# Attention over 8-wide heads: softmax sums from a ones column beside the values, and a division per query between two transposes

### What does this kernel compute?

```python
def attention(h, mask, wq, wk, wv, wo):          # layers 0 and 1, B=32, T=128, D=128, H=16, DH=8
    q, k, v = (split_heads(h @ w) for w in (wq, wk, wv))      # layer 0: with biases, q and k rotated
    scores = einsum('bhqd,bhkd->bhqk', q, k) / sqrt(8)
    scores = where(mask[:, None, None, :], scores, -inf)
    p = softmax(scores, axis=-1)                              # over the keys
    out = einsum('bhqk,bhkd->bhqd', p, v)
    return merge_heads(out) @ wo                              # added to the residual with its bias
```

### What was edited?

The sum matmuls and their ones block are gone. In each 32-wide padded value block of a head, one column is set to one for good in the setup, so that the weighted product gives 8 value rows and a sum row per head. The heads of a block of four are split over two column blocks of the PSUM bank, two heads in each. ACT copies both column blocks to SBUF (products), PE transposes them into the bank that also takes the maxima and the tokens (turn_products), DVE inverts 16 sums per query and multiplies them into the values by query (divide), PE turns the result back (turn_mixed), and ACT copies it to ot (by_channel). The rows of the output weight are put in the matching order on the host. DVE takes the first half of the tops ahead of divide instead of after it.

```diff
 RUNS = ((0, 0, 3), (0, 1, 2), (0, 2, 1))
 KS = 64
 HJ = H // 2
+SUM_AT = (16, 17, 0, 1)
...
             for p in range(3):
-                nc.gpsimd.memset(m.v_pad[p][:], 0.0)
+                nc.gpsimd.memset(m.v_pad[p][:], 0.0).then_inc(s.zero, 1)
+                pool.wait_ge(s.zero, p + 1)
+                for t in range(QUAD):
+                    at = SUM_AT[t]
+                    nc.gpsimd.memset(m.v_pad[p][:].rearrange("k b (c t) w -> k (b c) t w", t=QUAD)[:, :, t, at:at + 1], 1.0)
...
+            def products(n):
+                act.wait_ge(s.o_mm, n + 1)
+                if n > 0:
+                    act.wait_ge(s.o_turned, n)
+                nc.scalar.copy(o_sb[:], o_ps[:, 0:2 * T].rearrange("p (c t) -> p c t", t=T)).then_inc(s.o_sb, 1)
+
+            def by_channel(n):
+                g, b = n // G, n % G
+                act.wait_ge(s.mixed_turned, n + 1)
+                if b == 0 and g > 1:
+                    act.wait_ge(s.out_mm, g - 1)
+                nc.scalar.copy(ot[g % 2][:, T * b:T * (b + 1)], o_ps[:, 2 * T:3 * T]).then_inc(s.ot, 1)
+
...
                 if not rotate and g + 2 < NG and b == 1:
                     evacuate(g + 2, 0)
                     evacuate(g + 2, 1)
+                if n > 0:
+                    products(n - 1)
                 exps(n, 1)
+                if n > 1:
+                    by_channel(n - 2)
+            products(NB - 1)
+            by_channel(NB - 2)
+            by_channel(NB - 1)
             prepare(nc, m, ACT.Sqrt)
...
             def divide(n):
-                g, b = n // G, n % G
-                dve.wait_ge(s.o_mm, n + 1)
+
+                dve.wait_ge(s.o_turned, n + 1)
+                turned = tr_ps[:, 2 * T:4 * T]
+                sums = bass.AP(turned.tensor, turned.offset + SUM_AT[0],
+                               [list(turned.ap[0]), [T + SUM_AT[2] - SUM_AT[0], 2], [32, NQ], [1, 2]])
+                nc.vector.reciprocal(recip[:].rearrange("p (b c a) -> p b c a", b=2, c=NQ), sums).then_inc(s.recip, 1)
+                dve.wait_ge(s.recip, n + 1)
                 if n > 0:
-                    dve.wait_ge(s.o_free, n)
-                nc.vector.reciprocal(recip[:], o_ps[:, T:2 * T]).then_inc(s.recip, 1)
-                dve.wait_ge(s.recip, n + 1)
-                if b == 0 and g > 1:
-                    dve.wait_ge(s.out_mm, g - 1)
-                nc.vector.tensor_tensor(ot[g % 2][:, T * b:T * (b + 1)], o_ps[:, 0:T], recip[:],
-                                        ALU.mult).then_inc(s.o_free, 1)
+                    dve.wait_ge(s.mixed_turned, n)
+                for b in range(2):
+                    values_in = turned[:, T * b:T * (b + 1)].rearrange("p (c w) -> p c w", w=32)[:, :, 16 * b:16 * (b + 1)]
+                    scale = recip[:, DH * b:DH * (b + 1)].rearrange("p (c a) -> p c a", a=2)
+                    nc.vector.tensor_tensor(
+                        mixed[:, 64 * b:64 * (b + 1)].rearrange("p (c a d) -> p c a d", c=NQ, a=2),
+                        values_in.rearrange("p c (a d) -> p c a d", a=2),
+                        scale.unsqueeze(3).to_broadcast([128, NQ, 2, DH]), ALU.mult).then_inc(s.mixed, 1)
 
...
             for n in range(NB):
                 g, b = n // G, n % G
+                if n + 1 < NB:
+                    tops(n + 1, 0)
                 if n > 1:
                     divide(n - 2)
-                if n + 1 < NB:
-                    tops(n + 1, 0)
                 between(g, b, 0)
                 if n + 1 < NB:
...
                 if n > 0:
                     pe.wait_ge(s.ht, min(n - 1 + AHEAD + 1, NB))
+                if n > 2:
+                    pe.wait_ge(s.mixed, 2 * (n - 2))
                 nc.tensor.transpose(tr_ps[:, 0:T], top[n % 2][:], m.ident[:]).then_inc(s.top_mm, 1)
 
...
             def weighted(n):
+
                 pe.wait_ge(s.t_free, 2 * n + 2)
                 if n > 0:
-                    pe.wait_ge(s.o_free, n)
+                    pe.wait_ge(s.o_sb, n)
+                if n > 1:
+                    pe.wait_ge(s.ot, n - 1)
                 pe.wait_ge(s.v, n // G + 1)
                 for t in range(QUAD):
                     for c in range(NQ):
-                        h = QUAD * c + t
-                        nc.tensor.matmul(o_ps[32 * c:32 * c + 32, 0:T], v_pad[n // G % 3][:, n % G, h, :],
-                                         probs[n % 2][:, T * h:T * (h + 1)], start=t == 0, stop=t == QUAD - 1)
-
-            def sums(n, half):
-                for t in range(2 * half, 2 * half + 2):
-                    for c in range(NQ):
-                        h = QUAD * c + t
-                        last = nc.tensor.matmul(o_ps[32 * c:32 * c + 32, T:2 * T], m.ones8[:, t, :],
-                                                probs[n % 2][:, T * h:T * (h + 1)], start=t == 0, stop=t == QUAD - 1)
-                if half == 1:
-                    last.then_inc(s.o_mm, 1)
+                        h, block_at = QUAD * c + t, T * (t // 2)
+                        last = nc.tensor.matmul(o_ps[32 * c:32 * c + 32, block_at:block_at + T], v_pad[n // G % 3][:, n % G, h, :],
+                                                probs[n % 2][:, T * h:T * (h + 1)], start=t % 2 == 0, stop=t % 2 == 1)
+                last.then_inc(s.o_mm, 1)
+
+            def turn_products(n):
+                pe.wait_ge(s.ht, min(n + 3 + AHEAD, NB))
+                pe.wait_ge(s.top_t, min(n + 3, NB))
+                pe.wait_ge(s.o_sb, n + 1)
+                if n > 0:
+                    pe.wait_ge(s.mixed, 2 * n)
+                for b in range(2):
+                    last = nc.tensor.transpose(tr_ps[:, T * (2 + b):T * (3 + b)], o_sb[:, b, :], m.ident[:])
+                last.then_inc(s.o_turned, 1)
+
+            def turn_mixed(n):
+                pe.wait_ge(s.mixed, 2 * n + 2)
+                pe.wait_ge(s.o_sb, min(n + 2, NB))
+                if n > 0:
+                    pe.wait_ge(s.ot, n)
+                nc.tensor.transpose(o_ps[:, 2 * T:3 * T], mixed[:], m.ident[:]).then_inc(s.mixed_turned, 1)
 
             def project_out(g):
-                pe.wait_ge(s.o_free, G * (g + 1))
+                pe.wait_ge(s.ot, G * (g + 1))
...
                 if b == 3 and g > 0:
                     project_out(g - 1)
+                if n > 1:
+                    turn_products(n - 2)
                 if n > 0:
                     weighted(n - 1)
                 if more:
                     scores(n + 1, 1)
                 scores_by_key(n, 1)
-                if n > 0:
-                    sums(n - 1, 0)
                 if more:
                     turn_tops(n + 1)
-                if n > 0:
-                    sums(n - 1, 1)
+                if n > 1:
+                    turn_mixed(n - 2)
                 if b < 3 and front and (rotate or b != 1):
                     project(g + 2, 2 * b)
+            turn_products(NB - 2)
             weighted(NB - 1)
-            sums(NB - 1, 0)
-            sums(NB - 1, 1)
+            turn_mixed(NB - 2)
+            turn_products(NB - 1)
+            turn_mixed(NB - 1)
             project_out(NG - 1)
...
+    def by_block(w):
+
+        return w.reshape(NQ, 2, 2, DH, w.shape[1]).transpose(1, 0, 2, 3, 4).reshape(w.shape)
```

More of the change, by code:

```diff
@@ L112, in setup @@
         gate_ps = ps("gate_ps")
-        s = sems(ctx, nc, "setup", "cond_in", "mod_in", "x_in0", "x_in1", "x_in2", "x_in3", "rows_in", "mask_in", "w_in", "made", "others", "silu", "mod_mm", "mods",
+        s = sems(ctx, nc, "setup", "cond_in", "mod_in", "x_in0", "x_in1", "x_in2", "x_in3", "rows_in", "mask_in", "w_in", "made", "zero", "others", "silu", "mod_mm", "mods",
                  "tables", "gates", "masks", "bn", "stats", "scratch", "spread", "chain")
@@ L150, in _ @@
             nc.gpsimd.memset(m.same_head[:], 1.0).then_inc(s.made, 1)
-            nc.gpsimd.memset(m.ones8[:], 0.0).then_inc(s.made, 1)
             nc.gpsimd.memset(m.ones64[:], 1.0).then_inc(s.made, 1)
-            pool.wait_ge(s.made, 6)
+            pool.wait_ge(s.made, 5)
             nc.gpsimd.affine_select(out=m.ident[:], in_=m.ident[:], compare_op=ALU.is_equal, fill=0.0, base=0,
@@ L157, in _ @@
             for r in range(2):
-                pool.wait_ge(s.made, 7 + r)
+                pool.wait_ge(s.made, 6 + r)
                 nc.gpsimd.affine_select(out=m.pair_row[DH3 * r:DH3 * (r + 1), :, :], in_=m.pair_row[DH3 * r:DH3 * (r + 1), :, :],
@@ L161, in _ @@
                                         channel_multiplier=1).then_inc(s.made, 1)
-            pool.wait_ge(s.made, 9)
+            pool.wait_ge(s.made, 8)
             nc.gpsimd.affine_select(out=m.same_head[:], in_=m.same_head[:], compare_op=ALU.is_ge, fill=0.0, base=0,
                                     pattern=[[-DH, H], [0, DH]], channel_multiplier=1).then_inc(s.made, 1)
-            for t in range(QUAD):
-                nc.gpsimd.memset(m.ones8[:, t, DH * t:DH * (t + 1)], 1.0).then_inc(s.made, 1)
-            pool.wait_ge(s.made, 14)
```

(13 more changed lines are left out.)

### Where does the old version spend its time?

One profiled execution on the slowest core, in us unless ns is written; L12 is line 12 of the kernel. 1 busy time (PEld: TensorE's weight loads), 2 busy tenths in 40 slices (PEclk: granted clock), 3 DMA queues, 4 the chain that ended last, 5 costly groups with the idle time before them and its releaser, 6 DMA issues. The chain is left out here.

```text
span 1363.2 us, 34914 instructions
## 1 busy us (share of the span) xinstructions
PE 1146.2 (84%) x13802; PEld 806.7 (59%) x13802; DVE 788.4 (58%) x1575; ACT 631.0 (46%) x1081; POOL 286.2 (21%) x307
## 2 busy tenths in 40 slices
PE   2599998698488888699786589999999999998598
PEld 2256656456266666456575456666676666666466
DVE  6478888633267778545387646555555555555322
ACT  2144443354355454343377655555544545453153
POOL 5435432010324240011264300000000000000131
PEclk9799999899689999899897899999999999998799
DMA  7544443000444542000100201111111111111101
GB/s 258 119 86 96 100 103 73 2 0 1 97 92 107 107 107 61 1 1 0 62 2 1 124 17 33 41 37 31 31 38 39 31 31 35 40 33 31 32 24 39
DMA packets 41471, 73.70 MB, mean 54 GB/s; under 512 B 8144, under 2 KB 29072, under 8 KB 37776
## 3 DMA queue, kind: packets, MB, share of 16 engines
q1 hardware_dynamic: 40880, 71.17, 21.3%
q10 hardware_dynamic: 480, 0.96, 0.2%
HBM read 40.59 MB, written 14.73 MB: 41 GB/s over the span
## 5 line engine op out<-in xcount | busy, mean ns | idle before, releaser
L559 DVE TENSOR_REDUCE top<-att_s_ps 128x8 f32<-128x1024 f32 x128 | 156.2, 1221 | 71.0 <-PE att_s_ps L696 71.0
L1712 PE MATMUL att_m_ps<-att_ht,w 128*128 128x256 f32 x512 | 123.7, 396 | 13.0 <-ACT att_ht L1547 13.0
L479 ACT ACTIVATE att_probs<-att_t_ps,all_masked_cols 128x1024 f32<-128x1024 f32 x64 | 71.3, 1114 | 116.7 <-PE att_t_ps L723 116.7
L477 ACT ACTIVATE att_probs<-att_t_ps,all_masked_cols 128x1024 f32<-128x1024 f32 x64 | 71.3, 1114 | 107.1 <-PE att_t_ps L723 107.1
L1712 PEld LDWEIGHTS att_m_ps<-att_ht,w 128*128 128x128 f32 x512 | 91.5, 193 | 37.3 <-ACT att_ht L1547 14.2
L1570 ACT ACTIVATE att_probs<-att_t_ps 128x512 f32<-128x512 f32 x128 | 71.3, 599 | 87.4 <-PE att_t_ps L1756 87.4
L1631 DVE RECIPROCAL att_recip<-att_sum_ps 128x512 f32<-128x512 f32 x32 | 107.3, 3353 | 4.6 <-PE att_sum_ps L1780 2.6
L1554 ACT COPY att_qk<-att_m_ps 128x512 f32<-128x512 f32 x128 | 74.9, 585 | 71.4 <-PE att_m_ps L1712 71.4
L1752 PEld LDWEIGHTS att_t_ps<-att_qk 64*128 64x128 f32 x1024 | 79.3, 190 | 45.9 <-issue 29.9
L1752 PE MATMUL att_t_ps<-att_qk 64*128 64x128 f32 x1024 | 97.1, 308 | 0.4 <-DVE att_top_t L1615 0.4
L1530 POOL TENSOR_TENSOR tokens<-tokens,att_gated_bias 128x256 f32 (+1 forms) x16 | 11.7, 729 | 406.1 <-DVE att_xn L293 406.0
(11 more groups left out here) (231 smaller groups left out, 2288.2 us busy)
## 6 DMA issues: line engine op xcount, KB each, us to landing
att_spread<-att_recip SPq DMA_DIRECT2D x256, 64.0 KB, 2.0
q_scratch<-att_q_parts SPq DMA_DIRECT2D x16, 384.0 KB, 3.3
k_scratch<-att_k_parts SPq DMA_DIRECT2D x16, 384.0 KB, 6.2
q_stack<-q_scratch SPq DMA_DIRECT2D x32, 192.0 KB
k_stack<-k_scratch SPq DMA_DIRECT2D x32, 192.0 KB
q_stack<-q_scratch SPq DMA_DIRECT2D x32, 128.0 KB
k_stack<-k_scratch SPq DMA_DIRECT2D x32, 128.0 KB
gates_l<-gate_scratch SPq DMA_DIRECT2D x1, 4096.0 KB, 12.6
```

The source lines that it names most:

```text
L559: nc.vector.tensor_reduce(top[n % 2][:].rearrange("p (r k) -> p r k", r=2)[:, :, QUAD * half:QUAD * (half + 1)], s_ps[:].rearrange("p (r h ...
L1712: last = nc.tensor.matmul(m_ps[i % 2][:, C * k:C * (k + 1)], m.w3[:, at:at + 128], ht[:], start=True, stop=True)
```

### How fast was the old version?

| quantity | value |
| --- | --- |
| median of 3 runs | 1364.54 us (1363.8 to 1365.25) |
| profiled execution: its own time / span | 1364.92 us / 1363.2 us |
| busy over the span: PE, DVE, ACT, POOL | 1146.2, 788.4, 631.0, 286.2 us |
| 140 to 180 us, attention of layer 0: PE, DVE, ACT busy | 36.60, 33.03, 19.04 us of 40 |
| 220 to 260 us, its end, no projections: PE, DVE, ACT busy | 32.43, 29.90, 17.07 us of 40 |
| 460 to 500 us, attention of layer 1: PE, DVE, ACT busy | 35.86, 30.70, 19.30 us of 40 |
| granted TensorE clock in these three stretches | 1.00, 1.00, 1.00 of full speed |
| tops, first and last start, layers 0 and 1 together | 60.0 and 552.4 us |

### Did it help?

The edit cost 1.4% of the run time.

The changed kernel took 1384.98 us (median of 4 runs, 1383.68 to 1388.78) against 1364.89 us (1363.8 to 1371.35, 4 runs) for the kernel before in the same session: ratio 1.0143, 95% interval 1.0115 to 1.0171, about 20 us slower. The profiled execution of after took 1383.68 us with a span of 1382.0 us, 18.8 us more than the span before.

A forecast was written before the change was run, and what follows sets the result against it. The prediction took the step's loop through TensorE and VectorE, neither full, as the bound. Terms of +17, -4 and +2 us made +15 us, rounded down to +12 us: 1376 us, 8 in 10 between 1350 and 1394 us.

The forecast's parts named there:

- slower at 0.68: Whole kernel: the chance given to its becoming slower by over 0.2% was 0.68.
- a step is a loop through TensorE and VectorE: Each step: neither engine is full; scores, maximum, turn and cast alternate between them, so delaying weighted delays the step.
- the weighted product would start about 1.85 us after the first exponentials: TensorE, steps with a modulate: two transposes wait for modulate, putting weighted up to 0.8 us later than before.
- this costs 0.6 us a step: Steps with a modulate: 0.6 us lost, 0.2 us given back on average, net +0.4 us in 42 steps, +17 us.
- the time given back: Steps ending with a projection: second sums less one transpose save about 0.33 us, 0.2 us on average.
- the 11 other steps of each layer would gain 4 us in all: Steps without modulate: no such wait, shorter division, fewer sums; about -0.2 us each, -4 us.
- the longer tail of each layer costs 2 us: End of each layer: a longer tail adds about 1 us per layer, +2 us in all.
- 3 us more would go to slack that had not been seen: Whole kernel: the sum of +15 us was rounded down to +12 us for unseen slack.
- The strongest way to a faster kernel: TensorE: idle time absorbs the wait, 64 sequences each keep 0.33 us, -21 us, 1343 us; faster by over 0.2%: 0.24.

### Why was the prediction right about the direction and the wait, and what it mis-sized and left out?

The main cause of the measured 20 us is the wait for modulate. The turned products go to the PSUM bank that also takes the transposed tokens, so their two transposes wait until ScalarE has modulated the tokens of the same step, and the weighted product stands behind them on TensorE. With the tokens' transpose, norm and modulate moved ahead of that wait, and all else of the change kept, the kernel took 1356.6 us instead of 1385.0 us; the same move in the kernel before changed nothing (1367.4 us against 1365.9 us). That wait alone, put into the kernel before, made it 12.3 us slower. In the full change the loss has two parts. By the step lengths (a step runs from one cast of the maxima to the next), longer steps at full clock make 8.9 us, and 13.6 us more came mostly in steps in which TensorE's clock fell; the steps without a modulate gave 4.2 us back.

The Trainium skill (PSUM — Partial Sum Buffer, "PSUM bank collisions raise a hardware error") has the rule behind the wait: guard PSUM by bank and quadrant with semaphores, not by address. No run here shows a collision; these kernels guard the bank with semaphores, and the traces show what that costs.

Point by point, of a prediction of 1376 us (1350 to 1394) with slower at 0.68:

- That a step is a loop through TensorE and VectorE, and that whatever delays the weighted product delays the step: right, with some slack. The wait put alone into the kernel before lengthened every kind of step by 0.22 to 0.59 us. In the first step of a group, weighted came 0.46 us later and the step grew by 0.22 us.
- That the weighted product would start about 1.85 us after the first exponentials of its step instead of 1.05 us: right, it was 1.89 us.
- That this costs 0.6 us a step, less 0.2 us for the sums that are gone, +17 us over the 42 steps with a modulate: mis-sized, by about a factor of two. It measured 8.9 us where the clock was full. The term that failed is the time given back. In steps that end with a projection, the second burst of sums (0.64 us) had stood in front of it; after, the projection starts 0.27 us behind the turned maxima instead of 0.83 us, which is 0.56 us and not 0.33 us. Most of the difference is that the transpose in its place costs 0.11 us in a row of PE work and not the 0.33 us that a single one takes from start to end. In the steps behind a projection the exponentials therefore came 0.64 us sooner after the cast (1.55 instead of 2.19 us), and weighted 0.65 us later after the exponentials (1.88 instead of 1.23 us). So these steps stayed at 6.5 us, and only those without one grew, by 0.47 us and 0.84 us.
- That the 11 other steps of each layer would gain 4 us in all: right, 4.2 us.
- That the longer tail of each layer costs 2 us: it cost nothing. From the last tops start to the first up matmul of the layer's MLP it is 20.3 us before and 20.1 us after in layer 0, 20.6 and 20.4 us in layer 1.
- That 3 us more would go to slack that had not been seen: no such term is left over. The slack of about 0.25 us in the first step of each group is already in the 8.9 us.
- Not in the prediction at all: TensorE's clock. In layer 1 the granted clock from 400 to 540 us fell from 1.00 to 0.90, 6 of 16 middle steps took 7 us and more, and the same weighted matmuls took 1.94 us instead of 1.08 us in one of them. What the step lengths leave beside the 8.9 us is 13.6 us, most of it such steps. The errors had opposite signs: the sum was +12 us, and the step lengths give 8.9 + 13.6 - 4.2 = 18.3 us. That 1376 us lies only 9 us from the measured 1385 us is in part luck, since without the clock the terms measured here leave 4.7 us.

On the clock, the runs show that the wait and the missing sum matmuls act together. With the wait alone, and the sums in place, no step from 4 on (counted from 0, in both layers) had a granted clock below 0.98. With the sums gone and the modulate early there were 3 such steps; with the sums gone and the wait there, 12, of which 9 lie in the steps that still have a modulate, against 1 of the 3. With redundant scores put into the idle time and the wait kept, there were 2, the clock from 400 to 540 us was 0.99, and the first 21 steps of layer 1 fell from 141.3 to 134.2 us; the kernel's time moved by less than its runs differ (1382.4 us against 1385.0 us). All of these counts are of one execution of each kernel, and the medians do not show this share by itself. The Trainium skill (TensorE: Matmul & The Clock Gate, "What's actually happening") names two rates, 2.4 GHz when busy and 1.2 GHz when idle; the trace agrees on the two rates, with granted shares of 1.00 and 0.51. That layer 1 has more slow steps than layer 0 (6 middle ones against 2) goes with its long waits: TensorE was idle for about 1.08 us in 8 of its 16 middle steps and in 4 of those of layer 0, as layer 1 has one projection less in its group of four. Half of them were slow in either layer, and two more steps of layer 1 came behind a slow one. Why one half and not the other is open.

The strongest way to a faster kernel was that idle time would absorb the wait and each sequence would keep the saved sums, for 1343 us. It was not so in the changed kernel, but part of that saving exists: without the wait the kernel reached 1356.6 us, 0.66% below the kernel before (0.40% to 0.92%).

### What carries over to other kernels?

When a change moves an intermediate into a PSUM bank that other tiles use, list every engine that touches that bank in the same step. The new work waits for the latest of them, however cheap it is by itself. Here the wait stood in TensorE's fixed order ahead of the product that the step turns on, and it outweighed the work saved. Before giving the change up, see whether the tenant of the bank that comes late can be moved forward: here that turned 20 us lost into 9 us won. And when a change both takes work off TensorE and makes it wait, read its granted clock step by step as well as the waits: here either alone cost little or no clock, and the two together lowered it in 12 steps.

### What did the runs show of the hardware that was not expected?

- The clock fell where TensorE had no long idle time: its longest wait in the step from 471.54 to 478.81 us was 1.08 us, with one of 0.88 us before the step began. The granted clock in windows of 2 us read 1.00, 0.64, 0.51, 1.00. The same two waits left the clock at 1.00 in other steps of the same layer, such as the one from 500.01 to 506.00 us.
- A 128x128 float32 transpose that takes 0.33 us alone costs 0.11 to 0.17 us in a row of TensorE work, in the kernel after: starts of 174.03 us for the transpose and 174.14 us for the next matmul, and of 466.66 us and 466.83 us for another such pair.
- VectorE's reciprocal took 952 ns for 128 elements a partition and 255 ns for 16: (952 - 255) / 112 is 6.2 ns for each further element.
